# Order of transfers and additions at the two ends of an attention and expert kernel

### Which function is being tuned?

```python
xn = _layernorm(x)                                # x: 4 x 1024 x 128
x1 = xn + positions
Q, K, V = (x1 @ W.T + b for each)                 # 16 heads of 8
attn = softmax(Q @ K.T / scale * scale_matrix)
z = x1 + (attn @ V) @ Wo.T + bo
a = (z - mean(z)) / sqrt(var(z) + eps) * gamma + beta
mask = one_hot(top_k(softmax(xn @ gate_w + gate_b), 2)).sum(1) > 0
f = sum over chosen e of relu(xn @ w1[e] + b1[e]) @ w2[e] + b2[e]
out = x + a + f
```

### What does the change do?

`load_max` is put ahead of the wait for the expert results and their loads. At the end, `behind` issues its three pieces at steps 2, 3 and 5 (before: 4, 5 and 7). The first half's statistics come before the last reciprocals, and the additions of expert results into the batches are split around them. The normalisation is written as (y - mean) * gamma, then * r + X, in two joined operations per tile, where it was (y - mean) * r, * gamma and + X in three. In front, `gate_logits(2)` goes ahead of the first maxima and `gate_logits(3)` behind their second item, the ranks' product goes behind `project_v(2)`, and VectorE's `normalise(1)` ahead of the two last parts of q and k.

```diff
@@ -613,11 +613,11 @@
                         store_sums(w - 1)
                         if w + 2 > FFN_FIRST:
                             load_blocks(w + 2 - FFN_FIRST)
+                        load_max(w + 1)
                         if w == NW - 2:
                             sp.wait_ge(y_placed, SLOT_BLOCKS * 16)
                             sp.wait_ge(xpb_ready, B)
                             load_results(sp, 0)
-                        load_max(w + 1)
                         if w + 2 == FFN_FIRST:
                             load_blocks(0)
                         if w == 1:
@@ -884,6 +884,7 @@
                     turn_tokens(1)
                     gate_logits(1)
                     turn_tokens(2)
+                    gate_logits(2)
                     turn_tokens(3)
 
 
@@ -893,8 +894,6 @@
                             pe.wait_ge(v_read, 1)
                         max_item(i, 0, 0)
                         if i == 1:
-                            gate_logits(2)
-                        if i == 3:
                             gate_logits(3)
                             pe.wait_ge(late_in, 3 * 16)
                             turned(bank[0:E, 7, 0:D], b2_in[:], ident[:]).then_inc(b2_turned, 1)
@@ -903,12 +902,12 @@
                     for b in range(1, B):
                         project_q(b)
                         project_k(b)
+                        project_v(b)
                         if b == 2:
                             pe.wait_ge(ranks_counted, 1)
                             mm(bank[:, 6, SUMS_AT:SUMS_AT + E], below[:], prefix[1][:, PAD + TILES - 1, :], start=True, stop=True)
                             mm(bank[:, 6, SUMS_AT + E:SUMS_AT + 2 * E], ones[:], prefix[1][:, PAD + TILES - 1, :], start=True,
                                stop=True).then_inc(ranks_summed, 1)
-                        project_v(b)
 
 
                     pe.wait_ge(ones_in, 2 * 16)
@@ -958,11 +957,11 @@
 
                     def behind(t):
 
-                        if t == 4:
+                        if t == 2:
                             project_others(0)
+                        if t == 3:
+                            move_shares(0, slice(0, CH), 1)
                         if t == 5:
-                            move_shares(0, slice(0, CH), 1)
-                        if t == 7:
                             project_last(0, 1)
 
                     pair(NW - 2, (NW - 2) % (2 * RING), after=steps_of(NW - 3), items=False)
@@ -1300,9 +1299,9 @@
                     rest(0, q32, q_read, q_rest)
                     inverse_root(OTHERS, 2)
                     rest(1, k32, k_read, k_rest)
+                    normalise(1)
                     last_part(0, q32, q_second, q_parts)
                     last_part(1, k32, k_second, k_parts)
-                    normalise(1)
                     take_v(0)
                     normalise(2)
                     normalise(3)
@@ -1507,25 +1506,27 @@
                         v.tensor_scalar(half_of(v8, h), half_of(mean_var2, h)[:, :, 1], LN_EPS, None,
                                         ALU.add).then_inc(row_var, 1)
 
-                    def half_normalise(h):
+                    def half_centre(h):
+
+
+                        for t in range(h * HT, (h + 1) * HT):
+                            ch.done(v.scalar_tensor_tensor(y[:, t, :], y[:, t, :], mean_var2[:, t, 0:1], gam_row[:], ALU.subtract, ALU.mult))
+
+                    def half_result(h):
 
                         dve.wait_ge(row_std if h else roots_made, 1)
-                        r, yh = half_of(r8, h), half_of(y, h)
+                        r = half_of(r8, h)
                         if h:
                             ch.link(v.reciprocal(r, half_of(s8, h)))
                             ch.link(v.tensor_tensor(r, r, half_of(v8, h), ALU.mult))
                             ch.link(v.tensor_tensor(r, r, half_of(s8, h), ALU.add))
                             ch.link(v.tensor_scalar(r, r, 0.5, None, ALU.mult))
                             ch.link(v.reciprocal(r, r))
+                        ch.settle()
                         for t in range(h * HT, (h + 1) * HT):
-                            ch.done(v.tensor_scalar(y[:, t, :], y[:, t, :], mean_var2[:, t, 0:1], r8[:, t:t + 1], ALU.subtract, ALU.mult))
-                        ch.settle()
-                        ch.link(v.tensor_tensor(yh, yh, gam_row[:].unsqueeze(1).to_broadcast([P, HT, D]), ALU.mult))
-
-                    def half_result(h):
-
-                        v.tensor_tensor(half_of(result, h), half_of(y, h), X[:, LAST * NT + h * HT:LAST * NT + (h + 1) * HT, :],
-                                        ALU.add).then_inc(result_ready, 1)
+                            last = v.scalar_tensor_tensor(result[:, t, :], y[:, t, :], r8[:, t:t + 1], X[:, LAST * NT + t, :], ALU.mult, ALU.add)
+                            if t == (h + 1) * HT - 1:
+                                last.then_inc(result_ready, 1)
 
                     def add_results(s, batches):
 
@@ -1547,18 +1548,20 @@
                     dve.wait_ge(result_ready, LAST + CREDIT_RESULT)
                     add_results(0, range(B))
                     scale_sums(0, slice(0, CH), 1)
-                    add_results(1, range(B))
+                    add_results(1, range(0, 2))
+                    half_statistics(0)
+                    half_centre(0)
+                    add_results(1, (LAST,))
                     for n, cols in enumerate(LAST_COLS):
                         dve.wait_ge(last_sums, n + 1)
                         v.reciprocal(inverse[:, 1, cols], sums[:, 1, cols]).then_inc(shares_ready, 1)
+
+                    add_results(1, (LAST - 1,))
                     for n, cols in enumerate(LAST_COLS):
                         scale_sums(1, cols, 2 + n)
-
-                    half_statistics(0)
+                    half_result(0)
                     half_statistics(1)
-                    half_normalise(0)
-                    half_result(0)
-                    half_normalise(1)
+                    half_centre(1)
                     half_result(1)
 
                 @block.gpsimd
```

### What did one profiled run look like?

The page is one execution under the profiler, slowest core; times in us unless marked ns, Lnnn a source line. Parts: engine busy times, 40 slices in busy tenths (PEclk is TensorE's granted clock), DMA queues, the critical chain, the costliest instruction groups (busy, mean ns, idle before and its releaser), DMA issues.

```text
span 925.2 us, 16354 instructions
## 1 busy us (share of the span) xinstructions
PE 832.4 (90%) x5643; PEld 318.4 (34%) x5643; DVE 734.2 (79%) x859; ACT 688.9 (74%) x1490; POOL 441.4 (48%) x662
## 2 busy tenths in 40 slices
PE   1688799899899999999999999999999999999673
PEld 1544111111234334343333334344333344433112
DVE  7868789899777798787777897877777897877167
ACT  2313378888788888888888887888888887888761
POOL 0020675765756545355736446375535344384301
PEclk9657679999999999999999999999999999999976
DMA  4367332312342654233343555233433532221713
GB/s 124 102 233 190 71 106 67 93 46 67 98 133 71 187 162 134 76 113 95 102 135 95 150 167 161 63 115 104 119 100 101 170 102 89 71 96 39 199 27 92
DMA packets 67999, 103.18 MB, mean 112 GB/s; under 512 B 12734, under 2 KB 43614, under 8 KB 67918
## 3 DMA queue, kind: packets, MB, share of 16 engines
q0 software_dynamic: 15520, 54.46, 19.4%
q1 hardware_dynamic: 50052, 46.68, 17.8%
q10 hardware_dynamic: 2346, 1.00, 0.4%
HBM read 75.03 MB, written 30.76 MB: 114 GB/s over the span
## 4 chain that ended last, share of the span: by engine, by line
PE 27%; POOL 23%; issue 22%; ACT 13%; DMA 7%; DVE 6%; SPq 1%; POOLq 0%; ACTq 0%; DVEq 0%
PE bank L769 7%; ACT shared L1139 7%; POOL slot_rows L1643 6%; PE bank L723 6%; PE bank L794 4%; ACT shared L1120 4%; PE bank L806 3%; DMA shared<-weight_rows,weight_row 3%; POOL shared L1656 3%; DMA y_rows<-shared 2%; DVE row_max L1318 2%; POOL y_rows L1668 2%; PE bank L758 2%; POOL shared L1665 1%; DMA QS<-max_parts 1%
## 5 line engine op out<-in xcount | busy, mean ns | idle before, releaser
L1318 DVE TENSOR_REDUCE row_max<-bank 128x1 f32<-128x1024 f32 x512 | 615.1, 1220 | 144.4 <-PE bank L723 139.9
L1139 ACT ACTIVATE shared<-bank 128x512 f32<-128x512 f32 x1024 | 541.7, 611 | 108.5 <-PE bank L758 104.0
L758 PE MATMUL bank<-QS,KS 51*128 51x512 bf16 x1024 | 319.8, 388 | 19.0 <-DMA QS<-max_parts 11.2
L723 PE MATMUL bank<-KS,QS 48*128 48x512 bf16 x1024 | 312.9, 397 | 21.0 <-DVE row_max L1318 9.7
L769 PE MATMUL bank<-shared,VS 128*32 128x512 f32 x2048 | 275.7, 611 | 0.0
L723 PEld LDWEIGHTS bank<-KS,QS 48*128 48x128 bf16 x1024 | 60.5, 95 | 292.7 <-issue 138.4
L1626 POOL COPY VS<-V 128x32 f32<-128x32 f32 x128 | 25.1, 210 | 188.2 <-PE bank L769 188.0
L758 PEld LDWEIGHTS bank<-QS,KS 51*128 51x128 bf16 x1024 | 70.7, 94 | 92.7 <-ACT shared L1139 65.9
L1656 POOL DMA_INDIRECT shared<-weight_rows,weight_row x72 | 69.6, 967 | 64.3 <-DMA shared<-weight_rows,weight_row 51.0
L1120 ACT ACTIVATE shared<-bank,shared 128x128 f32<-128x128 f32 x288 | 82.4, 368 | 13.3 <-PE bank L794 13.3
L1668 POOL DMA_INDIRECT y_rows<-shared x72 | 73.2, 1017 | 35.5 <-POOL shared L1665 18.0
(11 more groups left out here) (234 smaller groups left out, 500.2 us busy)
## 6 DMA issues: line engine op xcount, KB each, us to landing
slot_rows<-shared SPq DMA_DIRECT2D x1, 4644.0 KB, 15.8
shared<-slot_rows SPq DMA_DIRECT2D x24, 193.5 KB
attn_sums<-sums SPq DMA_DIRECT2D x120, 32.0 KB
q_parts_rows<-parts SPq DMA_DIRECT2D x24, 128.0 KB, 2.7
k_parts_rows<-parts SPq DMA_DIRECT2D x12, 256.0 KB, 3.7
KS<-k_parts_rows SPq DMA_DIRECT2D x32, 96.0 KB
QS<-max_parts SPq DMA_DIRECT2D x192, 2.0 KB
work<-attn_sums SPq DMA_DIRECT2D x6, 512.0 KB, 5.4
```

Of the source, the lines that this page charges most:

```text
L723: last = mm(bank[:, 2 * (i % 2) + c, :], QS[rows, q:q + P], KS[rows, k:k + CH], start=True, stop=True)
L758: mm(logits_bank(t, u, wide, steps), KS[rows, k:k + P], QS[rows, q:q + CH], start=True, stop=True).then_inc(tile_ready, 1)
L1139: nc.scalar.activation(probs[:, t % 2, u, :], logits_bank(t, u, wide, steps), ACT.Exp).then_inc(tile_out, 1)
L1318: v_.tensor_reduce(row_max[:, half, n:n + 1], two_banks(2 * (i % 2)), AX_X, ALU.max).then_inc(item_read, 1)
```

### How long did it take before?

| what | value |
|---|---|
| time, median of 3 (range) | 925.45 us (925.41 to 925.83) |
| profiled execution: its time / its span | 927.02 us / 925.2 us |
| busy share: PE, DVE, ACT, POOL | 90%, 79%, 74%, 48% |
| granted clock of PE, mean | 0.942 |
| last maxima's parts (POOL, L1638): start, length | 862.23, 0.42 us |
| last product of the weighted sum (PE L769): start, length | 904.39, 1.04 us |
| last addition into the result (DVE L1527): start, length | 921.91, 0.69 us |

### What happened to the run time?

Faster: a run takes 1.0% less time than it did.

The kernel takes 916.55 us after the change (median of 4 runs, 916.5 to 916.81) against 925.64 us before (4 runs): ratio 0.9899, 95% interval 0.9882 to 0.9916, so 9.1 us faster. The kernel before varies between 923.7 and 927.7 us over all its runs here, and its profiled execution lies near the upper end; differences of 1 to 2 us between two single executions are therefore not read as effects.

A forecast was written before the change was run, and what follows sets the result against it. TensorE was taken to be busy almost throughout the steady stretch, with single transfers and VectorE setting the time at the two ends. 925.45 less 12 us at the end and 4 us in front gave 909.5 us, range 904.5 to 915.5.

The forecast's parts named there:

- The 11.2 us go: End: with the last maxima sent first, landing near 870, TensorE's 11.2 us stop for them disappears.
- product moved to step 5: Last pair: this product waits for VectorE, which waits for the later results; about 2 us given back.
- The loads' landing: End: the results' loads start 4 us later, share bandwidth with GpSimd's, and are in at 883 to 885.
- The rival that I had named: Last pair: TensorE waits for VectorE, 11.2 us return, later q and k cost 2 us; near 928 us; slower 0.02.
- 3 us more: Behind the last weighted sum: statistics, an addition and GpSimd roots leave the path, gamma product joined; about 3 us gained.
- Front: 4 us: Front: the second batch of maxima could start 5 us earlier, GpSimd's row scatter may not follow fully; 4 us gained.
- the regrouped gate products: Front: with the earlier second normalisation, they let the first row maxima end perhaps 1.3 us sooner.
- The other step: Front: the third value product, 3.61 us, goes ahead, where TensorE had waited for the ranks until 84.50.
- the forecast 5 us: Front: the second batch of maxima, at 96.10, could start 5 us earlier.
- The second normalisation 2.4 us earlier: Front: moved 2.4 us earlier, it helps the first row maxima end perhaps 1.3 us sooner.

### Why was the prediction partly right and its gain too high?

The forecast was 909.5 us, 16 us less; 9.1 us came. The main cause of the gain was right: the last row maxima waited in the sync queue behind the results' loads, and TensorE stood 11.2 us for them. With that load alone moved ahead, the kernel before took 915.27 us (ratio 0.9887, interval 0.9857 to 0.9917), as much as the whole change (0.9899, interval 0.9882 to 0.9916). The last pair starts 12.9 us earlier in the profiled execution: the 11.2 us, and 1.7 us by which this execution was ahead of that one before the end began.

Point by point:

- *"The 11.2 us go"*: right. No TensorE wait for the last maxima is left. A little more went with it: TensorE had run at half clock (granted clock 0.50) for 5.6 us behind that stop, and with the load alone moved the last pair took 20.3 us instead of 21.5.
- *"The product moved to step 5 waits for VectorE, so I give back about 2 us"*: the mechanism was right and this term was mis-sized. The last pair took 27.8 us instead of 21.5, so 6.3 us went back. The loads' landing came as forecast (883 to 885; measured 884.5, with the DMA engines 0.88 busy from 871 to 885), and so did VectorE's wait for it, but I counted the wait on TensorE as nearly hidden. TensorE was already at the piece at 885.1 us, because the pair had moved forward by 12.9 us, and the piece within it by 5.3 us (two steps earlier, and no half clock at the pair's start), while the scaled sums it needs were made at 890.0. It stood 4.9 us, and then ran 4.9 us at half clock (granted clock 0.50). With the scaling put ahead of VectorE's additions the pair took 20.8 us and the kernel 912.46 us; with the pieces at their old steps the kernel took 913.83 us. So the loss came from the order on VectorE together with the earlier step, not from the loads landing later: with the old steps they landed no earlier (VectorE's additions begin at 885.29 instead of 884.60). Not all 6.3 us reached the end, since VectorE did other work during the stop: its last reciprocals waited 2.8 us for TensorE, and the old steps gave 2.7 us back, the scaling put ahead 4.1 us, with the results landing 1.3 us earlier. The rival that I had named, new stops in steps 2, 3 and 5, came true for step 5 alone.
- *"About 3 us more" behind the last weighted sum*: nearly right. From the last product to the end it is 15.9 us instead of 19.8; counted from the last reciprocals 15.4 instead of 19.3, so 4 us. But part of that work only moved ahead of the reciprocals, where the stop in step 5 hid it. Without the stop it holds them: with the pieces at their old steps they start 25.3 us after the last pair's start, against 22.7 with the load of the maxima alone moved, and from the pair's start to the end of the span it is 40.6 us against 42.4, a net gain of 1.8 us by these single executions.
- *"Front: 4 us"*: wrong. The three front moves alone gave a ratio of 1.0009 (0.9995 to 1.0022), nothing. The step that failed is that the regrouped gate products would end the first maxima 1.3 us sooner: they ended 2.7 us later (75.4 instead of 72.6), because VectorE, which sets the length of that stage, now starts on them at 54.0 instead of 49.4 us and has two items fewer done while TensorE makes gate products. With the gate products back the maxima ended at 70.9 us and the kernel took 913.46 us, 3.1 us less than the change. The other step, the third value product put into the wait for the ranks, worked: from the end of the first maxima to the start of the second batch's it is 18.92 us instead of 23.46. TensorE had stood only 2.8 us there, but had run at a granted clock of 0.54 behind it, and the value product took 3.61 us where it now takes 1.78. No run moved it alone. What was left of both, 1.8 us at the second batch (94.28 instead of 96.10), did not show in the time of the front moves alone. With the gate products back that batch starts at 89.76, 6.3 us earlier than before, so the forecast 5 us were to be had.
- *The second normalisation 2.4 us earlier* was without a use at its next step: TensorE turned the batch earlier, but ScalarE copied the result at 40.05 us instead of 40.19, since it was issuing loads until then.

In sum, 6.9 us were missed. The front, 4.0 us, and the larger give-back, 6.3 - 2 = 4.3 us, less 1 us by which the tail did better, make 7.3 us, which agrees within what executions differ by. With the scaling put ahead and the gate products put back the kernel took 909.94 us (4 runs, 907.83 to 914.47).

### What carries over to other kernels?

When a stop is removed, everything behind it reaches its own inputs earlier: list for each later wait the time at which its input is made, and subtract the shift from the consumer only. A transfer of 2 KB that the busiest engine needs should stand ahead of bulk loads in its queue, and a short operation on which that engine waits should stand ahead of bulk additions that wait for those loads. And where two engines alternate, moving work of the one ahead of the first shared item can delay the other, even if the first engine's total stays the same: here the gate products of two batches, 3.6 us each, one moved ahead of the first maxima and one two items forward, ended VectorE's stage 4.5 us later (75.4 instead of 70.9).

### What had not been expected of the hardware

A load's issue itself can hold the sync queue: the third issue of `XN<-y_rows` took 7.66 us in the changed kernel, where the four took at most 1.6 us each before. GpSimd's four loads of the second choice's results were being issued beside them (864.5 to 868.1 us), where before they began at 866.2, when the sync queue's four were nearly all issued (866.4); that this is the cause was not tried. The fourth load could only be issued at 874.02 and was the last to land, at 884.48, which is what VectorE's additions waited for. The price of a short stop in its own stretch also exceeds its length: behind 4.9 us of idleness came 4.9 us at 1.2 GHz, and the last pair was 7.0 us longer than in the same kernel with the scaling put ahead.
